# A two-layer graph network with a mixture of experts on one core: layer 1's dense matrices hold 128 nodes by half of the source blocks

### What does this kernel compute?

```python
# x (12500, 256) f32; src, dst (200000,) int32, dst sorted; edge_weight (200000,); 8 experts, top 2
def _gcn_conv(x, src, dst, ew, W, b, n_nodes):
    xW = x @ W
    deg = jax.ops.segment_sum(ew, dst, num_segments=n_nodes) + 1.0
    dinv = jnp.where(deg > 0, jax.lax.rsqrt(deg), 0.0)
    norm = dinv[src] * ew * dinv[dst]
    agg = jax.ops.segment_sum(norm[:, None] * xW[src], dst, num_segments=n_nodes)
    agg = agg + (dinv * dinv)[:, None] * xW
    return agg + b

def _moe(tokens, router_w, w1, b1, w2, b2):          # combine: the two best experts' weights
...
    for e in range(E):
        h = jax.nn.gelu(tokens @ w1[e] + b1[e], approximate=False)
        y = h @ w2[e] + b2[e]
        out = out + combine[:, e:e + 1] * y

h1 = relu(_gcn_conv(layernorm(x), src, dst, ew, W1, b1, n))
h2 = relu(_gcn_conv(h1, src, dst, ew, W2, b2, n))
x = x + h2
return x + _moe(layernorm(x), ...)
```

### What does the change do?

- The dense groups are 39 + 16 + 12 = 67 instead of 27 + 11 + 8 = 46, so layer 1 gathers 325 groups instead of 346.
- A dense matrix holds 128 nodes (65 before) by 49 source blocks (98 before). Each range of nodes takes two matrices, one for each half of the sources, and each tile is built twice: 268 tiles x 2 = 536 tile products, each 196 columns wide, where there were 184 of 392 columns. The block products stay 3 x 98 = 294, each with 128 columns instead of 65. The accumulator's dense add and the clearing of the matrix come six and five times (three and two before).
- Three tiles stand in one group's turn (one before), or four blocks (three before). The one-hot matrices have four buffers instead of two, the rows of a block four instead of six. By the lists of the code the tiles lie in 180 groups' turns and the blocks in 78.
- Iterations: 64 of three groups, 33 of four, and a last one of one group. Two blocks that no gathered edge reaches finish at slot 87, ahead of their place, and there is one slot less at the end (98 for 99). The experts' weights are loaded at slot 88 and not at slot 98, once the dense sums are done.
- The tests whether the inputs fit this layout, and the tables made for it, change with it (left out below).

```diff
--- before.py
+++ after.py
@@ -50,42 +50,53 @@
 OC = NP // LO + LOW
 OH = -(-OC // 2)
-DENSE = (27,11,8)
+DENSE = (39,16,12)
 PH = len(DENSE)
 GD = sum(DENSE)
 ND = GD * GT
 FIRST = [sum(DENSE[:p]) for p in range(PH + 1)]
 WT = 4
-DW = 65
-KW = WT * NB
-TB = 6
-PER = [R - 1] * GD + [R] * (NI - GD)
+DW = 128
+PIECES = 2
+HB = NB // PIECES
+KW = WT * HB
+HOT = 4
+TB = 4
+FINAL = 1
+SHORT = R * (NI - 1) + FINAL - (NG - GD)
+PER = [R - 1] * SHORT + [R] * (NI - 1 - SHORT) + [FINAL]
 CUM = [sum(PER[:i]) for i in range(NI + 1)]
 NG1 = CUM[NI]
-NS1 = 99
+NS1 = 98
 NSL = max(NS1, NI)
-RATE = 3
-assert NG1 == NG - GD and GD < NI and ND <= D and KW <= 512 and NS1 >= NI and GD <= GQ
+TILES = 3
+BLOCKS = 4
+GAP = 3
+EARLY, AT_SLOT = 2, 87
+assert NG1 == NG - GD and 0 < SHORT < NI - 2 and KW <= 512 and NS1 >= NI and GD <= GQ and PIECES * HB == NB and TILES <= HOT
 assert NB % 2 == 0 and NG * GE >= NEDGE and FULLC == GC - 1 and R * GT == 16 and NI == NB == YS * (NI // YS) == 2 * NS and NG == NS * SG == GQ * QG and QG == GC
 def dense_places():
-    tile_at, block_at, sum_at, n = [], [], [], R
-    for groups in DENSE:
-        tile_at += range(n, n + groups * GT)
-        n += groups * GT + 1
-        block_at += [n + b // RATE for b in range(NB)]
-        n = block_at[-1] + 1
-        sum_at.append(n)
-        n += 3
-    return tile_at, block_at, sum_at
-TILE_AT, BLOCK_AT, SUM_AT = dense_places()
-assert SUM_AT[-1] < NG1 - R
+    tiles, tile_at, block_at, sum_at, n = [], [], [], [], R
+    for p, groups in enumerate(DENSE):
+        for c in range(PIECES):
+            tiles += [(p, c, t) for t in range(FIRST[p] * GT, FIRST[p + 1] * GT)]
+            tile_at += [n + t // TILES for t in range(groups * GT)]
+            n = tile_at[-1] + 1
+            block_at += [n + b // BLOCKS for b in range(HB)]
+            n = block_at[-1] + 1
+            sum_at.append(n)
+            n += GAP
+    return tiles, tile_at, block_at, sum_at
+TILE, TILE_AT, BLOCK_AT, SUM_AT = dense_places()
+assert SUM_AT[-1] < CUM[AT_SLOT + 1]
 def build(nc, x, src, dst, ew, gw1, gb1, gw2, gb2, rw, ew1, eb1, ew2, eb2, out):
...
@@ -144,10 +158,10 @@
     lnscale, lnbias, lnsc_f, lnbi_f = behind(NB), behind(NB), dif, sq
     zeros = behind(3 * W)
     assert at[0] <= 4 * GW and GC * OC <= GC * 2 * OH
-    mat = wbuf[:, 0:(DW + WT - 1) * NB]
-    at[0] = (DW + WT - 1) * NB
-    key_s = [behind(KW) for u in range(2)]
-    low_s = [behind(P) for u in range(2)]
+    mat = wbuf[:, 0:DW * HB]
+    at[0] = DW * HB
+    key_s = [behind(KW) for u in range(HOT)]
+    low_s = [behind(P) for u in range(HOT)]
     iota_k = behind(KW)
     assert at[0] <= 4 * GW
     w1_s = wbuf[:, 0:NEXP * KD * D].rearrange("p (e k n) -> p e k n", e=NEXP, k=KD)
@@ -169,15 +183,17 @@
     aggS = tile(KD * P).rearrange("p (k n) -> p k n", k=KD)
     assert at2[0] == 11 * D
     hS2 = work[:, 8 * D:10 * D]
-    rows_in = [front[0], front[1], hS2[:, 0:D], hS2[:, D:2 * D], x2, work[:, 5 * D:6 * D]]
+    rows_in = [x2, free, hS2[:, 0:D], hS2[:, D:2 * D]]
+    low_t, key_t = work[:, 5 * D:5 * D + ND], [work[:, 8 * D - ND:8 * D], past]
+    assert 2 * ND <= 3 * D
     assert len(rows_in) == TB
     at2[0] = 0
     def row(words):
         return tile(words)[0:1, :]
-    rows = row(3 * NG).rearrange("o (t g) -> o t g", t=3)
-    ones_row = row(NG)
+    rows = row(4 * NG).rearrange("o (t g) -> o t g", t=4)
+    one = row(1)
     xcum = row(NG + 1)
     taken = row(2 * (NSL + 1)).rearrange("o (l s) -> o l s", l=2)
     slotf = row(5 * NSL).rearrange("o (t s) -> o t s", t=5)
...
@@ -733,9 +746,9 @@
             if last:
                 hidden1(last)
                 table2(last)
-            if k == NI:
-                act.wait_ge(s_dense, PH)
+            if k == AT_SLOT + 1:
+                act.wait_ge(s_dense, PH * PIECES)
                 act.dma_start(w1_s, ew1.rearrange("e (k p) n -> p e k n", p=P)).then_inc(s_experts, 16)
                 act.dma_start(w2_s, ew2.rearrange("e (k p) n -> p e k n", p=P)).then_inc(s_experts, 16)
             if s:
@@ -1020,16 +1036,16 @@
             pe.wait_ge(s_hot, b + 1)
             wait(pe, s_mat, b - 1)
-            pe.matmul(psY[b % 2][:, 0:KW], low_s[b % 2], key_s[b % 2], start=True, stop=True).then_inc(s_outer, 1)
+            pe.matmul(psY[b % 2][:, 0:KW], low_s[b % HOT], key_s[b % HOT], start=True, stop=True).then_inc(s_outer, 1)
         def dense(j):
-            p, b = divmod(j, NB)
+            b = j % HB
             if b == 0:
-                pe.wait_ge(s_mat, FIRST[p + 1] * GT)
+                pe.wait_ge(s_mat, sum(place <= BLOCK_AT[j] for place in TILE_AT))
             pe.wait_ge(s_rowsin[j % TB], (j // TB + 1) * 16)
             for k in range(KD):
-                m = pe.matmul(psY[k][:, 0:DW], rows_in[j % TB][:, k * P:(k + 1) * P], mat[:, b:b + (DW - 1) * NB + 1:NB],
-                              start=b == 0, stop=b == NB - 1)
+                m = pe.matmul(psY[k][:, 0:DW], rows_in[j % TB][:, k * P:(k + 1) * P], mat[:, b:b + (DW - 1) * HB + 1:HB],
+                              start=b == 0, stop=b == HB - 1)
             m.then_inc(s_block, 1)
         def group1(n):
@@ -1045,8 +1061,8 @@
         for i in range(NS1 + 1):
             last, s = s, Slot(i, i % 2) if i else None
             if i < NI:
-                group1(CUM[i])
-                group1(CUM[i] + 1)
+                for n in range(CUM[i], min(CUM[i] + 2, CUM[i + 1])):
+                    group1(n)
             if s:
                 sums(0, s)
             if last:
...
@@ -1180,45 +1196,50 @@
         def tables():
...
@@ -1525,20 +1560,25 @@
         for r in range(R):
             selection(r)
-        v.wait_ge(s_past, 1)
         link(v.tensor_scalar(low_t.bitcast(I32), srcT[:, 0:ND], P - 1, None, ALU.bitwise_and))
         link(v.tensor_copy(low_t, low_t.bitcast(I32)))
-        link(v.tensor_scalar(key_t.bitcast(I32), srcT[:, 0:ND], P.bit_length() - 1, None, ALU.arith_shift_right))
-        link(v.tensor_copy(key_t, key_t.bitcast(I32)))
-        link(v.scalar_tensor_tensor(key_t, past, float(NB), key_t, ALU.mult, ALU.add))
+        high = key_t[0]
+        link(v.tensor_scalar(high.bitcast(I32), srcT[:, 0:ND], P.bit_length() - 1, None, ALU.arith_shift_right))
+        link(v.tensor_copy(high, high.bitcast(I32)))
+        link(v.scalar_tensor_tensor(key_t[1], past, float(HB), high, ALU.mult, ALU.add))
+        link(v.tensor_scalar(high, high, float(HB), float(HB * D), ALU.is_ge, ALU.mult))
+        link(v.tensor_tensor(key_t[0], high, key_t[1], ALU.add))
+        link(v.tensor_scalar(key_t[1], key_t[0], float(HB * (D + 1)), None, ALU.subtract))
         v.wait_ge(s_iotak, 1)
         v.wait_ge(s_plain, 32)
         link(v.memset(mat, 0.0))
         def hot(b):
-            wait(v, s_outer, b - 1)
-            v.tensor_scalar(low_s[b % 2], iota[:, :], low_t[:, b:b + 1], None, ALU.is_equal)
-            v.tensor_scalar(key_s[b % 2], iota_k, key_t[:, b:b + 1], ewT[:, b:b + 1], ALU.is_equal, ALU.mult).then_inc(s_hot, 1)
+            _, c, t = TILE[b]
+            wait(v, s_outer, b - HOT + 1)
+            v.tensor_scalar(low_s[b % HOT], iota[:, :], low_t[:, t:t + 1], None, ALU.is_equal)
+            v.tensor_scalar(key_s[b % HOT], iota_k, key_t[c][:, t:t + 1], ewT[:, t:t + 1], ALU.is_equal, ALU.mult).then_inc(s_hot, 1)
         def to_matrix(b, place):
             v.wait_ge(s_outer, b + 1)
@@ -1546,34 +1586,35 @@
             to = mat[:, bass.ds(place, KW)]
             v.tensor_tensor(to, to, psY[b % 2][:, 0:KW], ALU.add).then_inc(s_mat, 1)
-        def dense_sums(p, column):
-            v.wait_ge(s_block, (p + 1) * NB)
+        def dense_sums(n, column):
+            v.wait_ge(s_block, (n + 1) * HB)
             for k in range(KD):
                 to = accT[:, k, bass.ds(column, DW)]
                 t = v.scalar_tensor_tensor(to, psY[k][:, 0:DW], is_plain[:, 0:1], to, ALU.mult, ALU.add)
             t.then_inc(s_dense, 1)
-            if p + 1 < PH:
+            if n + 1 < PH * PIECES:
                 link(v.memset(mat, 0.0))
         for i in range(NI):
             s = Slot(i, i % 2, entry=slot_word(v, E1, i)) if i else None
             bases = bases_at(v, NG - CUM[i + 1], PER[i])
-            built = [b for b, n in enumerate(TILE_AT) if CUM[i] <= n + 1 < CUM[i + 1]]
-            places = words(v, tmat[0:1, built[0]:built[-1] + 1], len(built), 0, (DW - 1) * NB) if built else []
             for r in range(PER[i]):
                 q = CUM[i] + r
+                built = [b for b, n in enumerate(TILE_AT) if n == q]
+                if built:
+                    t = TILE[built[0]][2]
+                    places = words(v, tmat[0:1, t:t + len(built)], len(built), 0, (DW - WT) * HB)
                 add(q, bases[PER[i] - 1 - r])
+                for b in built:
+                    to_matrix(b, places[b - built[0]])
                 if q + R < NG1:
                     selection(q + R)
-                if s and r == 1:
+                if s and r == min(1, PER[i] - 1):
```

(89 more changed lines are left out.)

### What did one profiled run look like?

How to read it: one execution, slowest core, us unless ns; L and a number is a source line. 1 busy time by engine, 2 the same in 40 slices (tenths; PEclk the granted TensorE clock), 3 DMA queues, 4 the chain that set the end, 5 groups by cost and what they waited for, 6 DMA issues and landing times.

```text
span 4270.8 us, 77490 instructions
## 1 busy us (share of the span) xinstructions
PE 3805.2 (89%) x25852; PEld 3508.9 (82%) x25853; DVE 2707.0 (63%) x9240; ACT 816.0 (19%) x2536; POOL 2866.1 (67%) x3015
## 2 busy tenths in 40 slices
PE   7777877888778878876699999999999999999999
PEld 7466666777668767866699999999999999999999
DVE  7645555324542453233388888888888888888887
ACT  4400000000000000000122222222222222222222
POOL 3077777756776677677577666666666666666663
PEclk9978888778887887778699999999999999999999
DMA  6443333444345435533434333333333333333332
GB/s 153 121 110 114 114 113 114 145 140 128 111 137 162 134 111 164 157 112 112 135 114 116 108 107 108 109 109 110 109 106 109 108 109 111 108 107 108 109 108 60
DMA packets 277054, 503.64 MB, mean 118 GB/s; under 512 B 62040, under 2 KB 181019, under 8 KB 276654
## 3 DMA queue, kind: packets, MB, share of 16 engines
q0 software_dynamic: 141696, 387.11, 32.2%
q1 hardware_dynamic: 127050, 105.43, 8.0%
q10 hardware_dynamic: 7908, 6.06, 0.6%
HBM read 459.56 MB, written 38.80 MB: 117 GB/s over the span
## 4 chain that ended last, share of the span: by engine, by line
PE 66%; POOL 20%; issue 8%; DMA 5%; DVE 1%; ACT 1%; SPq 1%; ACTq 0%; DVEq 0%; POOLq 0%
PE part L962 20%; POOL msg L575 19%; PE psH L947 16%; PE psY L956 16%; PE psY L1031 4%; PE psH L962 3%; DMA work<-ytab 2%; PE psG L893 1%; DMA msg<-ytab,srcT 1%; PE psG L912 1%; DMA ytab<-msg 1%; PE psT L937 1%; POOL sel L546 1%; PE psY L823 1%; PE psT L929 1%
## 5 line engine op out<-in xcount | busy, mean ns | idle before, releaser
L575 POOL DMA_INDIRECT msg<-ytab,srcT x2952 | 2816.2, 954 | 1275.4 <-issue 805.7
L962 PE MATMUL part<-sel,msg 128*128 128x96 f32 x9056 | 1166.5, 286 | 151.3 <-DMA msg<-ytab,srcT 151.2
L962 PEld LDWEIGHTS part<-sel,msg 128*128 128x128 f32 x9056 | 1141.9, 203 | 187.1 <-DMA msg<-ytab,srcT 130.4
L947 PEld LDWEIGHTS psH<-work,wbuf 128*128 128x128 f32 x6272 | 809.5, 192 | 35.4
L956 PE MATMUL psY<-wbuf,work 128*128 128x256 f32 x3136 | 822.2, 385 | 0.0
L947 PE MATMUL psH<-work,wbuf 128*128 128x128 f32 x6272 | 812.1, 275 | 0.0
L1345 DVE TENSOR_SCALAR sel<-iota,relT,ewT 128x96 f32<-128x96 f32 x2952 | 778.5, 342 | 2.1 <-ACT accbuf L657 1.2
L712 ACT ACTIVATE work<-psH,b_s 128x128 f32<-128x128 f32 x1568 | 489.6, 363 | 1409.8 <-PE psH L947 1409.8
L956 PEld LDWEIGHTS psY<-wbuf,work 128*128 128x128 f32 x3136 | 535.7, 191 | 40.6 <-ACT work L712 0.3
L962 PEld LDWEIGHTS psH<-sel,msg 128*128 128x128 f32 x2752 | 436.5, 247 | 155.6 <-DMA msg<-ytab,srcT 139.5
L1354 DVE TENSOR_TENSOR accbuf<-accbuf,part 128x192 f32 x566 | 199.0, 352 | 560.7 <-PE part L962 559.4
(11 more groups left out here) (231 smaller groups left out, 2687.1 us busy)
## 6 DMA issues: line engine op xcount, KB each, us to landing
msg<-ytab,srcT POOLq DMA_INDIRECT x2952
work<-ytab SPq DMA_DIRECT2D x294, 128.0 KB, 3.6
ytab<-xS SPq DMA_DIRECT2D x100, 128.0 KB, 2.0
ytab<-msg SPq DMA_DIRECT2D x98, 128.0 KB, 1.8
xS<-in_x SPq DMA_DIRECT2D x98, 128.0 KB
out<-res SPq DMA_DIRECT2D x98, 128.0 KB
accbuf<-in_x SPq DMA_DIRECT2D x97, 128.0 KB, 2.9
wbuf<-in_L_ffn_w ACTq DMA_DIRECT2D x2, 2048.0 KB, 11.5
```

The source lines that it names most:

```text
L575: pool.indirect_dma_start(msg[:, r * GT + j, :], None, ytab[l], bass.IndirectOffsetOnAxis(ap=srcT[:, g * GT + j:g * GT + j + 1].bitcast(U3 ...
L947: mm = pe.matmul(psH[e % 2][:, m * P:(m + 1) * P], w1_s[:, e, k, m * P:(m + 1) * P], tokS[s.u][:, k, :], start=(k == 0), stop=(k == KD - 1))
L962: m = pe.matmul(slot[:, h * W:(h + 1) * W], msg[:, tile0 + j, h * P:(h + 1) * P], sel[:, sel0 + j, :], start=(j == 0), stop=(j == GT - 1))
```

### How fast was the old version?

| | |
|---|---|
| time, median of 3 runs | 4271.41 us (4269.4 to 4271.97) |
| profiled execution, its own time | 4272.66 us |
| its span | 4270.8 us |
| busy: PE / PEld / DVE / ACT / POOL | 89% / 82% / 63% / 19% / 67% |
| gathers (L575) | 2952, 954 ns each |
| granted TensorE clock, mean | 0.914 |

### What did the forecast say?

Layer 1 was taken to be paced by GpSimd's gathers wherever TensorE keeps up, with layer 2 unchanged. The terms -105 - 10 + 15 + 45 + 5 = -50 us gave 4221 us, range 4165 to 4305 us.

### What happened to the run time?

Faster: a run takes 1.8% less time than it did.

The kernel with the change takes 4192.26 us (median of 8 runs, 4190.21 to 4196.29) against 4271.04 us before in the same runs; the ratio is 0.9818, with a 95% interval of 0.9805 to 0.9832. That is 79 us or 1.8% less, clear of the scatter of the runs.

What follows compares the result with a forecast made beforehand.

Steps and rivals of the forecast that it cites:

- 84 gathers, -105 us: Layer 1, GpSimd: removing 21 gathered groups saves 84 gathers at 1.25 us each, -105 us.
- The end of layer 1, -10 us: Between layer 1's end and the next gather: a group's products and about one slot of 7 us go, -10 us.
- Three tiles in a turn, +45 us: Layer 1's tile turns: semaphores between VectorE and TensorE lose about 0.25 us in each of 180 turns, +45 us.
- VectorE's forecast busy time of about 4.0 us: Layer 1's tile turns: three tiles with selection and add take about 5 us by means, 4.0 if they overlap.
- The rival, turns of 5.8 us: Tile turns: VectorE and TensorE hand over three tiles in series, 5.8 not 5.25 us; 100 us more, 4320 us; slower 0.22.
- Four blocks in a turn, +15 us: Layer 1's block turns: same 294 blocks, four a turn; TensorE's pace and row waits grow per turn, on fewer turns, +15 us.
- a product of 96 columns is hardly dearer than one of 65: Block products on TensorE: the ground given for expecting that the blocks' columns should cost little; no size of its own.
- TensorE's waits for rows, forecast to grow per turn: Block turns: waits for rows (77.4 us) grow per turn and fall on fewer turns, part of +15 us.
- Preparation and clearing, +5 us: Clearing the matrix and longer preparation cost +5 us.

### Why was the prediction right, and which of its terms were not?

The forecast was 4221 us, faster, with a range of 4165 to 4305; the kernel takes 4192.3 us instead of 4271.0, 1.8% less. (A turn is the time from VectorE's add for one gathered group to the next; a tile turn holds dense tiles, a block turn dense blocks.) The main cause is the one forecast: layer 1 is paced by GpSimd's gathers, 1.25 us each, and the change has 84 fewer. With the new layout kept and the 46 dense groups put back the kernel took 4296.6 us, 104 us more than with 67 groups. All else in the change together costs 26 us against the kernel before, though TensorE's mean granted clock rose in it from 0.914 to 0.936, and layer 2 is untouched (2198.3 and 2198.5 us).

- **84 gathers, -105 us: right**, 104 us measured.
- **The end of layer 1, -10 us: right in kind**, 6 us measured, by one slot and a group less in the chain.
- **Three tiles in a turn, +45 us: wrong, nothing was lost.** The step that failed was to add 0.25 us a turn for semaphores on top of a turn of 5.0 us, although VectorE's forecast busy time of about 4.0 us left room below it. The busy time was right (208.9 us in 248, 4.1 a turn), and the handing over fits into the 0.9 us left (that the four buffers of one-hot matrices make this possible was not tried): tile turns take 4.86 us, and GpSimd keeps its pace, a gather every 1.27 us there. The rival, turns of 5.8 us because the three tiles are handed over in series, did not come about. It is not far: with four tiles in a turn the turns took 5.72 us and the kernel 4300.2 us in one run, against 4281.1 for the kernel before beside it, so that the whole gain was gone.
- **Four blocks in a turn, +15 us: the size was right by luck, the reason was not.** GpSimd's waits for TensorE in layer 1 grew from 111.7 to 134.0 us, and about 16 us were given back by them. But the step from "a product of 96 columns is hardly dearer than one of 65" to "the columns of a block product cost little" is false. It compared mean durations, which overlap in the pipeline and mix two clocks, and it compared columns that lie side by side with columns that lie 98 words apart. The spacing of the records at the 2.4 GHz level is 111 ns for 128 columns side by side, about 124 ns for 65 columns 98 words apart, and 230 ns for 128 columns 49 words apart. With the columns side by side the step would have held: 96 and 128 columns both take about 111 ns. So the block products of a turn went from twelve records at 124 ns, 1.5 us (2.5 us at the 1.2 GHz level, where one started every 210 ns), to sixteen at 230, 3.7 us. Three things went the other way, their shares not separated: the turns became fewer (78 for 99); TensorE's waits for rows, forecast to grow per turn, fell from 77.4 to 47.9 us, 0.8 to 0.6 a turn; and its granted clock in block turns rose from 0.75 and 0.79 (two stretches before) to 0.92 and 0.94 (two after).
- With the columns stored side by side the kernel took 4121.0 us, 71 us less; with all row loads but the first four taken out, which in effect leaves out the dense sums, 4118.5 us in one run; with both 4083.7 us in one run, where GpSimd waited 5.5 us in all for TensorE instead of 134.0. These two, the distance between columns and the loading of rows, are all but 5.5 us of GpSimd's waits for TensorE. They overlap: 71 + 74 us singly, about 109 together.
- The Trainium skill, SBUF — State Buffer, section "Door 1: The DMA port swizzle (why `[64,N]` ≈ `[32,N]`)", says in a note that SBUF has 16-byte lines and that each access which goes to a new line pays a penalty. It gives no figure for a matrix product; the 230 and 111 ns agree with it in direction.
- **Preparation and clearing, +5 us: too little.** The first gather comes 19.3 us later. 14.6 us of it is one wait for ScalarE's copy of the experts' biases, which the change moved from behind the 49 steps of VectorE's preparation to step 35 of them, together with a check of the dense tiles; GpSimd and TensorE wait behind VectorE there. With that check nine steps later the first gather came 15 us earlier and the kernel took 4182.7 us, 9.5 less. The other 4 to 5 us of the later start were not separated.

The 29 us between 4221 and 4192 are, with their signs, the tile turns (45 less lost), the preparation (14 more), the end of layer 1 (4 less won), the block turns (1 more) and 3 us between the profiled executions and the medians. So the forecast came as near as 29 us in part because errors of opposite sign met.

### What carries over to other kernels?

Where one engine issues at a fixed pace, price a change by the number of its issues, and every other engine's work in a turn only by what goes over that pace: three tiles cost nothing, a fourth 0.7 us a turn. Take the price of a matrix product from the spacing of its records in one stretch at one clock, never from the mean duration, and compare only operands read with the same distance between elements. A wait for something unrelated, put into the middle of a queue that others wait on, holds them up too: 14.6 us of it put off the first gather by 15 us and cost 10 to 14 at the end. Ask of each moved wait when what it waits for is done.

### What did the runs show of the hardware?

- A 128-column f32 operand read from SBUF with a column every 49 words doubles the time of a product: 230 ns a record for 111. With one every 98 words 65 columns take 124 ns. Per column that is 1.8 to 1.9 ns at both distances. Side by side there is no such price: 96 columns take 110 ns and 128 take 111.
- In block turns TensorE was granted 0.75 and 0.79 of its clock before, with waits for rows and messages between its work (179.0 of 213 us busy in the first of the two stretches); 0.92 and 0.94 after; and 1.00, its 2.4 GHz level, with the rows in place and 75.1 of 77 us busy.
- A 196-word add in runs of four words, 128 words apart, took 366 ns on VectorE, in one run of 196 words 356.
